# Two graph blocks: u rolled by its row tiles and gated once, the context product in three passes of halves, weights loaded from SP, a new order

**Trace summary.** How to read it: one execution, slowest core, us unless ns; L and a number is a source line. 1 busy time by engine, 2 the same in 40 slices (tenths; PEclk the granted TensorE clock), 3 DMA queues, 4 the chain that set the end, 5 groups by cost and what they waited for, 6 DMA issues and landing times.

```text
span 2572.5 us, 84893 instructions
## 1 busy us (share of the span) xinstructions
PE 2469.6 (96%) x26624; PEld 2315.1 (90%) x26624; DVE 2284.9 (89%) x7900; ACT 1404.6 (55%) x4764; POOL 1019.0 (40%) x1163
## 2 busy tenths in 40 slices
PE   3799999999999999999999999999999999999996
PEld 3799999999999999999999999999999999999985
DVE  4689999999999999999999999999999999999986
ACT  4455555555555555555555555555555555565542
POOL 0133343443443444434443443444433434434443
PEclk8899999999999999999999999999999999999998
DMA  5676676676676676676676676676676676676662
GB/s 163 205 222 207 207 220 203 201 227 200 205 227 197 204 231 197 201 230 198 204 233 195 204 234 194 204 233 196 203 232 195 203 230 199 202 226 201 201 197 67
DMA packets 373446, 527.25 MB, mean 205 GB/s; under 512 B 107408, under 2 KB 299408, under 8 KB 373392
## 3 DMA queue, kind: packets, MB, share of 16 engines
q1 hardware_dynamic: 370656, 523.01, 66.6%
q10 hardware_dynamic: 2736, 3.55, 0.4%
HBM read 299.90 MB, written 226.49 MB: 205 GB/s over the span
## 4 chain that ended last, share of the span: by engine, by line
PE 91%; DVE 3%; DMA 2%; issue 1%; ACT 1%; POOL 1%; SPq 0%; ACTq 0%; POOLq 0%; DVEq 0%
PE ps L964 24%; PE ps L965 23%; PE ps L966 23%; PE ps L1053 8%; PE ps L1072 7%; PE ps L1014 4%; PE ps L1027 4%; ACT scored L601 1%; DMA probsT<-probs_area 0%; DVE scored L744 0%; DMA ln<-in_ln 0%; SPq L378 0%; DVE scored L755 0%; DVE gated L822 0%; DMA h1T<-y_area 0%
## 5 line engine op out<-in xcount | busy, mean ns | idle before, releaser
L601 ACT ACTIVATE scored<-scored,neg_max 128x128 f32<-128x128 f32 x1536 | 594.9, 390 | 281.5 <-DVE inv_sum L768 279.9
L964 PE MATMUL ps<-hT_hi,w_lo 128*128 128x256 f32 x2304 | 662.6, 288 | 5.4 <-POOL hT_lo L530 5.4
L965 PE MATMUL ps<-hT_lo,w_hi 128*128 128x256 f32 x2304 | 644.5, 280 | 0.0
L966 PE MATMUL ps<-hT_hi,w_hi 128*128 128x256 f32 x2304 | 643.9, 279 | 0.0
L744 DVE CUSTOM_DVE_ANT_0 scored<-ps,bias 128x128 f32<-128x128 f32 x1536 | 351.9, 285 | 110.7 <-PE ps L1014 85.6
L964 PEld LDWEIGHTS ps<-hT_hi,w_lo 128*128 128x128 f32 x2304 | 433.1, 188 | 15.4 <-issue 6.8
L965 PEld LDWEIGHTS ps<-hT_lo,w_hi 128*128 128x128 f32 x2304 | 433.4, 188 | 8.5
L966 PEld LDWEIGHTS ps<-hT_hi,w_hi 128*128 128x128 f32 x2304 | 432.6, 188 | 0.0
L499 POOL TENSOR_TENSOR rstd<-var,half 128x2 f32<-128x2 f32 x128 | 88.4, 690 | 844.0 <-DVE var L900 498.1
L621 ACT ACTIVATE nT<-ps 128x512 f32<-128x512 f32 x384 | 227.3, 593 | 302.1 <-PE ps L966 301.8
L964 PE MATMUL ps<-xT_hi,w_lo 128*128 128x256 f32 x1152 | 342.9, 298 | 31.2 <-POOL xT_lo L494 30.5
(11 more groups left out here) (96 smaller groups left out, 5695.0 us busy)
## 6 DMA issues: line engine op xcount, KB each, us to landing
probs_area<-scored SPq DMA_DIRECT2D x512, 192.0 KB, 3.4
probsT<-probs_area SPq DMA_DIRECT2D x128, 768.0 KB, 4.4
xT_raw<-in_xT SPq DMA_DIRECT2D x64, 384.0 KB, 3.3
adj<-in_adj SPq DMA_DIRECT2D x192, 128.0 KB, 2.2
o_area<-turned SPq DMA_DIRECT2D x512, 48.0 KB, 1.7
o<-o_area SPq DMA_DIRECT2D x128, 192.0 KB, 3.0
x_nat<-in_x SPq DMA_DIRECT2D x64, 384.0 KB, 3.2
x1T_area<-turned SPq DMA_DIRECT2D x256, 96.0 KB, 2.3
```

Source lines behind the costliest of these rows:

```text
L601: last = nc.scalar.activation(scored[:, b, :, n], scored[:, b, :, n], ACT.Exp, bias=neg_max[:, b, n:n + 1], scale=-1.0, accum_out=row_sum[ ...
L964: nc.tensor.matmul(out_, a_lo, b_hi, start=start, stop=False)
L965: nc.tensor.matmul(out_, a_hi, b_lo, start=False, stop=False)
L966: return nc.tensor.matmul(out_, a_hi, b_hi, start=False, stop=stop)
```

**Starting point.**

| | before |
|---|---|
| time, median of 3 runs | 2582.53 us (2580.93 to 2584.42) |
| profiled execution: its own time / its span | 2574.24 / 2572.5 us |
| granted clock of the tensor engine, mean | 0.991 |
| PE busy | 2469.6 us (96%) |
| PE weight loads busy | 2315.1 us (90%) |
| DVE busy | 2284.9 us (89%) |
| ACT busy | 1404.6 us (55%) |
| POOL busy | 1019.0 us (40%) |
| chain that ended last: PE | 91% (context product L1072: 7%) |
| DMA | 527.25 MB, mean 205 GB/s |

**Reference program.**

```python
# block 0: 12 heads of 32, masked attention
q, k, v = x @ Wq + bq, x @ Wk + bk, x @ Wv + bv
s = q @ k.T / sqrt(32) + beta * adj          # -9e15 where adj is 0
x = layernorm(x + softmax(s) @ v)
# block 1: two gated layers
h = x
for l in range(2):
    u_left  = h @ (h @ W_left[l].T).T / sqrt(384)
    u_right = h @ (h @ W_right[l].T).T / sqrt(384)
    u = u_left * triu(adj) + u_right * triu(adj, k=1).T
    e = exp(u) * adj
    ctx = (e / (sum(e) + 1e-10)) @ (h @ W_lin[l].T + b_lin[l])
    h = relu(norm(ctx) * ln_a[l] + ln_b[l])
x = layernorm(x + h)
```

**Patch.** The core of the diff; unchanged stages and declarations are cut. `gate` is now loaded from memory already rolled (160 columns per row, each row tile starting at its own diagonal block), and the pool multiplies only the first and the last 32 of its 160 columns by a small triangle. The factor 1/sqrt(384) moves into exp.

```diff
 BANK_TILES = [
-    [Tile("n", (0, 1), 3), Tile("hlin", (0, 0), 3), Tile("scores", (0,), 0), Tile("scores", (1,), 0)],
...
+    [Tile("hlin", (1, 1), 5), Tile("scores", (0,), 0), Tile("scores", (1,), 0)],
+    [Tile("u", (1,), 5), Tile("hlin", (0, 0), 3), Tile("scores", (0,), 0), Tile("scores", (1,), 0)],
+    [Tile("n", (0, 1), 3), Tile("scores", (0,), 0), Tile("scores", (1,), 0)],
     [Tile("n", (0, 2), 3), Tile("qk", (2,), 0), Tile("scores", (0,), 0), Tile("scores", (1,), 0)],
+    [Tile("n", (0, 0), 3), Tile("ctx", (1, 1), 5), Tile("n", (1, 0), 4), Tile("ctx", (0, 1), 3)],
+    [Tile("v", (0,), 1), Tile("qk", (1,), 0), Tile("u", (0,), 3), Tile("oT", (1,), 1), Tile("hlin", (1, 0),
+     4)],
+    [Tile("v", (1,), 1), Tile("hlin", (0, 1), 3), Tile("oT", (0,), 1), Tile("ctx", (0, 0), 3)],
+    [Tile("n", (1, 2), 5), Tile("qk", (0,), 0), Tile("ctx", (1, 0), 5), Tile("n", (1, 1), 4)],
 ]
...
-        adj1 = [sb(f"adj1_{l}", [P, 2, G, N]) for l in range(L)]
-        gate = [sb(f"gate{l}", [P, G, 2, N]) for l in range(L)]
+        adj1 = [sb(f"adj1_{l}", [P, G, N]) for l in range(L)]
+        gate = [sb(f"gate{l}", [P, G, U_COLS]) for l in range(L)]
...
-        gated = sb("gated", [P, G, 2, N])
+        rolled = sb("rolled", [P, G, U_COLS])
         u = sb("u", [P, G, N])
-        att = sb("att", [P, G, N])
+        att_hi = sb("att_hi", [P, G, N], F32R)
+        att_lo = sb("att_lo", [P, G, N], F32R)
         hlin = sb("hlin", [P, G, D + ONES])
+        hlin_hi = sb("hlin_hi", [P, G, D + ONES], F32R)
+        hlin_lo = sb("hlin_lo", [P, G, D + ONES], F32R)
...  # SP
-                    sp.wait_ge(gate_ready[l].sem, apart(sp, g.value(gate_ready[l], 0)))
-                sp.dma_start(adj1[l][:, 0], adjT[g.index()]).then_inc(adj1_loaded[l].sem, 16)
-                sp.dma_start(adj1[l][:, 1], adj[g.index()]).then_inc(adj1_loaded[l].sem, 16)
+                    sp.wait_ge(u_gated[l].sem, apart(sp, g.value(u_gated[l], 0)))
+                sp.dma_start(adj1[l][:], adjT[g.index()]).then_inc(adj1_loaded[l].sem, 16)
+                sp.dma_start(gate[l][:], adj_rolled[g.index()]).then_inc(adj1_loaded[l].sem, 16)
...
-                    load_weights(sp, 0, CHUNKS)
+                    load_weights(sp, range(0, CHUNKS_QK, 2))
+                    load_weights(sp, range(CHUNKS_QK, CHUNKS))
+                    sp.dma_start(blin[:], blin_rows).then_inc(consts_loaded, 16)
...  # POOL
-                for side in range(2):
-                    last = nc.gpsimd.tensor_tensor(
-                        gate[l][:, :, 1 - side], adj1[l][:, side],
-                        tri[:, side:side + 1, :].broadcast_to([P, G, N]), ALU.mult)
+                own = gate[l][:].rearrange("p b (a q) -> p b a q", q=SQ)[:, :, 0::NQ]
+                nc.gpsimd.tensor_tensor(own, own, tri[:, None].broadcast_to([P, G, 2, SQ]), ALU.mult) \
+                    .then_inc(gate_ready[l].sem, 1)
+
+            def hlin_low(g, l, b):
+                pool.wait_ge(hlin_hi_ready[l].sem, g.value(hlin_hi_ready[l], b + 1))
+                nc.gpsimd.tensor_tensor(hlin_lo[:, b], hlin[:, b], hlin_hi[:, b].bitcast(F32), ALU.subtract) \
+                    .then_inc(hlin_split[l].sem, 1)
...  # ACT
-            load_weights(act, 1, CHUNKS_QK)
+            load_weights(act, range(1, CHUNKS_QK, 2))
...
-            load_weights(act, CHUNKS_QK + 1, CHUNKS)
-            act.dma_start(blin[:], blin_rows).then_inc(consts_loaded, 16)
...
-                nc.scalar.activation(u[:], u[:], ACT.Exp).then_inc(exp_ready[l].sem, 1)
+                wait_layer_before(act, g, l, att_split, 1)
+
+                for a in range(NQ):
+                    rows = slice(a * SQ, (a + 1) * SQ)
+                    if a:
+                        nc.scalar.activation(u[rows, :, 0:a * SQ], rolled[rows, :, N - a * SQ:N], ACT.Exp, scale=TEMPER)
+                    last = nc.scalar.activation(u[rows, :, a * SQ:N], rolled[rows, :, 0:N - a * SQ], ACT.Exp, scale=TEMPER)
+                last.then_inc(exp_ready[l].sem, 1)
+
+            def att_high(g, l):
+                act.wait_ge(att_ready[l].sem, g.value(att_ready[l], 1))
+                wait_layer_before(act, g, l, ctx_done, G)
+                nc.scalar.activation(att_hi[:], u[:], ACT.Identity).then_inc(att_hi_ready[l].sem, 1)
+
+            def hlin_high(g, l, b):
...
+                nc.scalar.activation(hlin_hi[:, b], hlin[:, b], ACT.Identity).then_inc(hlin_hi_ready[l].sem, 1)
...  # ACT's list of stages
+                if past: hlin_high(past, 1, 0)
                 if past: copy_n(past, 1, 2)
                 if now: exp_scores(now, 0, 0)
                 if now: exp_scores(now, 0, 1)
                 if now: exp_scores(now, 0, 2)
+                if now: exp_scores(now, 1, 0)
+                if now: exp_scores(now, 1, 1)
+                if now: exp_scores(now, 1, 2)
+                if past: exp_gates(past, 1)
                 if leaving: copy_n(leaving, 0, 0)
                 if leaving: copy_n(leaving, 0, 1)
-                if now: exp_scores(now, 1, 0)
-                if past: exp_gates(past, 1)
+                if past: hlin_high(past, 1, 1)
+                if past: att_high(past, 1)
                 if leaving: copy_n(leaving, 0, 2)
-                if now: exp_scores(now, 1, 1)
-                if now: exp_scores(now, 1, 2)
                 if ahead: copy_qk(ahead, 0)
+                if last: h1_high(last)
                 if ahead: copy_qk(ahead, 1)
-                if last: h1_high(last)
                 if last: relu_h1(last)
-                if past: make_z(past, 1, 0)
-                if past: make_z(past, 1, 1)
                 if ahead: copy_qk(ahead, 2)
+                if past: make_z(past, 1, 0)
+                if leaving: hlin_high(leaving, 0, 0)
+                if past: make_z(past, 1, 1)
+                if leaving: hlin_high(leaving, 0, 1)
                 if leaving: exp_gates(leaving, 0)
                 if last: copy_n(last, 1, 0)
+                if leaving: att_high(leaving, 0)
...  # DVE
-                for a in range(NQ):
-                    rows = slice(a * SQ, (a + 1) * SQ)
-                    cols = slice(a * SQ, a * SQ + U_COLS)
-                    last = nc.vector.tensor_tensor(gated[rows].rearrange("p b s n -> p b (s n)")[:, :, cols],
...
+                nc.vector.tensor_tensor(rolled[:].rearrange("p b n -> p (b n)"), ps[tile][:, 0:G * U_COLS],
+                                        gate[l][:].rearrange("p b n -> p (b n)"), ALU.mult) \
+                    .then_inc(u_gated[l].sem, 1)
...
-                nc.vector.tensor_tensor(u[:], gated[:, :, 0], gated[:, :, 1], ALU.add).then_inc(u_ready[l].sem, 1)
+                nc.vector.tensor_tensor(rolled[:, :, 0:SQ], rolled[:, :, 0:SQ], rolled[:, :, N:U_COLS], ALU.add) \
+                    .then_inc(u_ready[l].sem, 1)
...
-                nc.vector.tensor_tensor(att[:], u[:], adj1[l][:, 0], ALU.mult).then_inc(att_ready[l].sem, 1)
+                nc.vector.tensor_tensor(u[:], u[:], adj1[l][:], ALU.mult).then_inc(att_ready[l].sem, 1)
+
+            def att_low(g, l):
+                dve.wait_ge(att_hi_ready[l].sem, g.value(att_hi_ready[l], 1))
+                nc.vector.tensor_tensor(att_lo[:], u[:], att_hi[:].bitcast(F32), ALU.subtract) \
+                    .then_inc(att_split[l].sem, 1)
...  # PE
-                            last = nc.tensor.matmul(tile[a * SQ:(a + 1) * SQ, b * GN + cols.start:b * GN + cols.stop],
+                            last = nc.tensor.matmul(tile[a * SQ:(a + 1) * SQ, b * U_COLS:(b + 1) * U_COLS],
...
-                nc.tensor.matmul(tile[:, 0:D + ONES], att[:, b], hlin[:, b], start=True, stop=True) \
-                    .then_inc(ctx_done[l].sem, 1)
+                split_product(tile[:, 0:D + ONES], att_hi[:, b], att_lo[:, b], hlin_hi[:, b], hlin_lo[:, b],
+                              True, True).then_inc(ctx_done[l].sem, 1)
...  # PE's list of stages
+                if past: make_n(past, 1, 2)
                 if now: make_v(now, 0)
                 if now: make_v(now, 1)
-                if past: make_hlin(past, 1, 0)
+                if past: make_u(past, 1)
                 if leaving: make_n(leaving, 0, 0)
                 if leaving: make_n(leaving, 0, 1)
+                if past: make_hlin(past, 1, 1)
                 if leaving: make_n(leaving, 0, 2)
+                if leaving: make_hlin(leaving, 0, 0)
                 if ahead: make_qk(ahead, 0)
-                if past: make_hlin(past, 1, 1)
-                if leaving: make_hlin(leaving, 0, 0)
                 if ahead: make_qk(ahead, 1)
                 if past: context(past, 1, 0)
                 if past: context(past, 1, 1)
                 if ahead: make_qk(ahead, 2)
                 if leaving: make_u(leaving, 0)
-                if now: attend(now, 0)
                 if ahead: scores(ahead, 0)
                 if leaving: make_hlin(leaving, 0, 1)
                 if last: make_n(last, 1, 0)
+                if now: attend(now, 0)
```

(132 more changed lines are left out.)

42 lines of the change are left out of this document (10 added, 32 removed).

**Outcome.** New time over old: 0.9959, so close to no change.

| | before | after |
|---|---|---|
| time, median of 6 runs each | 2582.02 us | 2570.55 us (2568.34 to 2574.80) |
| ratio, 95% interval | | 0.9959 (0.9946 to 0.9972) |
| profiled execution: its own time / its span | 2574.24 / 2572.5 us | 2572.19 / 2570.5 us |

The change makes the kernel 11.5 us faster; 42 us were forecast. The profiled execution of the kernel before is one of its shorter ones, 8 us under its median, so the two spans lie closer together than the medians, and its trace may show fewer waits than a median run has.

A forecast was written before the change was run, and what follows sets the result against it. The prediction took the tensor engine to bound the steady stretch and counted only the context product's saving, 0.65 us in each of 64 steps: 2582.5 - 42 = 2540 us, range 2512 to 2578.

The forecast's parts named there:

- The tensor engine sets the pace: Steady stretch: tensor engine busy 495.93 of 500 us, so only its own work or a wait before it moves the end.
- The context product goes from 2.75 to 2.10 us a step, 42 us in all: Context product on the tensor engine: three passes at 0.174 us each save 0.65 us per step, times 64 steps.
- The products for u keep their count and shape: Tensor engine, products for u: count and shape unchanged by the change; no time counted for them.
- The vector engine's relief is off the path, I count nothing: Vector engine: gate operations about 185 us less, low half of att 83 us back, smaller sum; counted as nothing.
- I leave start and end as they are: Start and end of the kernel: weights bound by transfers whoever issues them, so no change counted.
- The way to the other side: Scalar engine hands over q and k's third block or att's high half late: 1.2 us wait per step, 2617 us; slower 0.13.

**Why the prediction was wrong.**

The main cause: the three passes on the context product do save 36 us, but the rest of the change costs 26 us. With the product put back to one fp32 matmul and all else left changed, the kernel took 1.010 of the time before, where the whole change took 0.9959. A step of the loop (one of 64, each the work of one group of two graphs) that has no wait is 0.41 us longer by this rest, and by the trace 0.32 us of that stand where the tensor engine changes between full and 32-wide tiles, which the new order makes it do more often. The forecast, 42 us faster, had a term for the passes and none for the order; measured were 11.5 us.

- **"The tensor engine sets the pace"** was right, as far as it goes. It was busy 495.93 of 500 us before and 498.03 after. But 1% of idle time was not nothing: it was one wait of 0.68 us in front of the layer 0 context product, in 37 of 52 steps of the profiled run, for a vector operation that had given way to a pool operation. With the pool's affine operations cut to 2 columns that wait was gone and the kernel before fell by 1.72%, 44 us.
- **"The context product goes from 2.75 to 2.10 us a step, 42 us in all"** was somewhat too large. With the product put back, the steps grew by 0.50 to 0.52 us, 33 us in all; the rest of the 36 us is that more steps had the wait. Part of the excess was the reading of 1.54 us as the product's own time: that piece stands only in steps in which the tensor engine had waited for the product, 1.35 us in the others.
- **"The products for u keep their count and shape", and so nothing else on the tensor engine moves**: this is the step that failed. Count and shape stayed, the neighbours did not. Before, the products on 32-wide tiles (u, attend, scores) stood in two runs per step; after, in three, and u's 48 matmuls for layer 1, now alone between full products, took 1.77 us of the chain where they had taken 1.63. The extra start-to-start time at the borders, where a product on narrow tiles begins or ends, sums to 1.70 us a step in place of 1.38. That a border costs time was shown by itself: with a product of 9 passes split by moving three of them between attend and scores, in a kernel without the waits, each step grew from 38.15 to 38.34 us and the kernel from 2539.25 to 2550.44 us. All of the change but the three passes made the kernel 1.0% slower (0.8 to 1.2%), 26 us, and steps without a wait 38.56 us in place of 38.15: 0.41 x 64 = 26 us. Of these 0.41 us the borders are 0.32, by the trace; the other 0.09 was not taken apart, and no run put back the old order alone.
- **"The vector engine's relief is off the path, I count nothing"** was right for its sum and wrong about its place. The vector engine's busy time fell by 136 us and a step gained nothing by that. But the change takes the sum of u's two sides over 256 columns (0.42 us, or 1.24 us when it gives way to a pool operation) off the chain that ends in front of the context product and puts others on it, and the share of disturbed steps fell from 37 to 28 of 52. With the pool's affine operations cut to 2 columns in both kernels, the disturbance is gone, and the changed kernel and the kernel before stand at 0.9834 and 0.9828 of the time before, equal; with it at 0.9959 and 1. So the measured gain is the difference in waits, 32 us in place of 44. The forecast had no term for them: that it had the direction right was luck. In both kernels the two operations meet in every steady step, the pool's ahead by 0.14 us; why the vector engine gives way in fewer of them after the change stays open.
- **"I leave start and end as they are"** missed by a few us at the end. The stretches there show it, before (first) and after (second):

```profile
2480.00:2500.00 20.00, 19.72 (x172) 17.75 (x170) 17.95 (x49) 9.54 (x19) 11.96 (x15) 1.00 0.60 186
2500.00:2520.00 20.00, 19.22 (x204) 17.67 (x203) 14.87 (x42) 6.69 (x13) 8.66 (x12) 1.00 0.33 94
2520.00:2540.00 20.00, 14.19 (x120) 11.30 (x118) 14.22 (x40) 6.81 (x14) 7.20 (x8) 0.89 0.33 93
```

```profile
2480.00:2500.00 20.00, 17.69 (x190) 16.80 (x179) 16.57 (x41) 9.79 (x26) 14.44 (x17) 1.00 0.44 120
2500.00:2520.00 20.00, 18.34 (x162) 17.32 (x161) 12.26 (x32) 12.29 (x29) 10.40 (x12) 1.00 0.21 65
2520.00:2540.00 20.00, 10.25 (x90) 9.04 (x89) 11.39 (x32) 7.88 (x19) 8.13 (x11) 0.75 0.33 95
```

  The tensor engine is busy 6.9 us less in these 60 us (46.28 against 53.13), and from the start of the last u product of layer 0 to the end of the span it is 64.0 us, not 57.2; in the two kernels with the pool's affine operations cut it is 59.2 and 55.0. So the end costs 4 to 7 us. That is read from the traces and was not tested.
- **The way to the other side** that was named, the scalar engine coming too late, did not come: its busy time rose by 365 us, and with the pool's affine operations cut the tensor engine was busy 500 of 500 us beside it.

The sum that the steps and runs give: the three passes -33, the rest of the steady step +26, the end +4 to +7, the waits -12 (32 us left of 44), together -12 to -15; measured -11.5 us, with an interval of 7 to 14. (The 36 and 26 us of the run with the product put back give the difference of the two kernels by their making; they are no check of it.)

**What to carry to other kernels.**

When the tensor engine is full, sum the borders as well as the products: list the order of full and 32-wide products before and after, and price each border by the chain (a piece of 24 or 48 matmuls that is 0.1 to 0.2 us longer beside one neighbour than beside another is that price). And when steady steps have two lengths with nothing between, look for one operation with two durations, and look at the pool operation beside it in the long steps and in the short ones: here a vector operation with two inputs in SBUF took 1.2 us where it gave way and 0.4 us where the pool's did (1.43 us in place of 1.07). Cutting that pool operation to 2 columns was worth 32 to 44 us here, more than the change.

**What the runs showed of the hardware.**

- Vector operations 128x256 with two SBUF inputs take 0.39 to 0.42 us alone. When they start 0.05 to 0.14 us into a pool operation of 1.0 to 1.1 us they can take 1.22 to 1.25 us, ending 0.28 us after it. The same pair with the same recorded 0.14 us between the starts can also end the other way, the vector operation in 0.42 us and the pool's in 1.43. Cutting the pool operations to 2 of 384 columns was worth 45 us of 2585 in the kernel before, whose trace showed the tensor engine 1% idle.
- A wait of the tensor engine can be put down to "issue" although an engine released it: the load that followed started 0.07 us after the late vector operation's end.
- Moving three of nine full passes between two narrow products of the same step costs 0.18 us a step; most of the cost stands behind the first full matmul after the narrow run (0.28 us to the next in place of 0.17) and the last one before it (0.27).
- Work taken off a full tensor engine can come back as wait: with the three passes put into the old order, about 0.5 us a step less of product gave 13 us, not 36. A step with the slow sum of u went from 38.9 to 38.7 us, as the tensor engine waited 0.85 us in place of 0.68, and such steps went from 37 to 49 of 52.
